# Float16 in place of float32r for two of the 1x1 convolutions of the last stage

### Which function is being tuned?

```python
# layer 0: project, clip, quantize to 8 bits, project back
im = relu(x) as [C, N*H*W];  mn = mean(im, axis=1);  im = im - mn
p = clip(u.T @ im, -cv, cv)
scale = 255 / (max(p) - min(p))              # by row
p = round((p - min(p)) * scale) / scale + min(p)
y = u @ p;  y = y - mean(y, axis=1) + mn
# layer 1: attention over channels, by sample
z = relu(bn(w_conv1 @ y))                    # 256 -> 256
d = relu(bn(w_dr @ z + b_dr))                # 256 -> 128
cov = (d - mean) @ (d - mean).T / (H*W)
r = einsum(w_row, bn(cov)) + b_row
att = sigmoid(w_fc @ r + b_fc)
out = y * att
```

### Which lines change?

The q of the last stage becomes float16, as do the two parts of both weights. For this, each output row of ud and w is multiplied by 128 over its sum of magnitudes (for ud) or by s_h, the scale of z that the readout applied until now (for w). The factors lie one to a partition and are needed along the free axis, so they are put on diagonals and spread by a matmul with ones. The readout of z loses its scale; that of y multiplies by att times the inverse row scale. The code of the matmuls is unchanged.

```diff
@@ -106,15 +106,17 @@
         wdrg_t = wdrg_t.rearrange("p (k o) -> p k o", k=K)
         wfc_t = wfc_t.rearrange("p (j k o) -> p j k o", j=J, k=K)
         nb = nb.rearrange("p (g o) -> p g o", g=G)
-        udh = sb("udh", [P, K, C], F32R)
-        udl = sb("udl", [P, K, C], F32R)
-        wh = sb("wh", [P, K, C], F32R)
-        wl = sb("wl", [P, K, C], F32R)
+        udh = sb("udh", [P, K, C], F16)
+        udl = sb("udl", [P, K, C], F16)
+        wh = sb("wh", [P, K, C], F16)
+        wl = sb("wl", [P, K, C], F16)
         vh = sb("vh", [P, K, P], F16)
         vl = sb("vl", [P, K, P], F16)
         wr = sb("wr", [P, J, P])
         s_h = sb("s_h", [P, K])
         s_inv = sb("s_inv", [P, K])
+        s_y = sb("s_y", [P, K])
+        scale_cy = sb("scale_cy", [P, K, 2])
         small = sb("small", [P, 8, K])
         mq, bh, abs_bh, t_d, t_inv, tb_d, abs_bd, row_scale = (small[:, n] for n in range(8))
 
...
@@ -365,15 +368,19 @@
 
             ud32, w32, v32 = u_t, w1u_t, wdrg_t
             absw, absv = w1_sb, wdr_sb[:].rearrange("p (k o) -> p k o", k=K)
+            absu = u_sb
             diags = wfc_sb[:, 0, 0:3 * P].rearrange("p (n c) -> p n c", n=3)
+            row_diags = wfc_sb[:, 1].rearrange("p (n c) -> p n c", n=2 * K)
+            scaled_u = u_sb
             shift_ps = ps("shift_ps", [P, BANK], b)
             spread_ps = ps("spread_ps", [P, BANK], b)
-            shift, sum_w, plain_bh, sum_v = (shift_ps[:, n * K:(n + 1) * K] for n in range(4))
+            shift, sum_w, plain_bh, sum_v, sum_u = (shift_ps[:, n * K:(n + 1) * K] for n in range(5))
             u_ps = ps("u_ps", [P, K, C], b)
             w1_ps = ps("w1_ps", [P, K, C], b)
             w1u_ps = ps("w1u_ps", [P, K, C], b)
             wdr_ps = ps("wdr_ps", [P, BANK], b)
             wfc_ps = ps("wfc_ps", [P, J, K, P], b)
+            rows_ps = u_ps
             block = b.enter_context(nc.Block())
 
             @block.sync
@@ -445,12 +452,18 @@
                 last.then_inc(turned, 1)
                 pe.wait_ge(abs_done, 1)
                 for m in range(K):
-                    for weights, column, out_sums in ((absw, ones[:, 0:1], sum_w), (w1g_t, None, plain_bh)):
+                    for weights, column, out_sums in ((absw, ones[:, 0:1], sum_w), (w1g_t, None, plain_bh),
+                                                      (absu, ones[:, 0:1], sum_u)):
                         for k in range(K):
                             last = nc.tensor.matmul(out_sums[:, m:m + 1], weights[:, k, m * P:(m + 1) * P],
                                                     mn[:, k:k + 1] if column is None else column,
                                                     start=k == 0, stop=k == K - 1)
                 last.then_inc(sums_done, 1)
+                pe.wait_ge(rows_made, 1)
+
+                nc.tensor.matmul(rows_ps.rearrange("p m o -> p (m o)"), ones[:],
+                                 row_diags.rearrange("p n c -> p (n c)"),
+                                 start=True, stop=True).then_inc(rows_spread, 1)
                 pe.wait_ge(abs_done, 2)
                 for k in range(K):
                     last = nc.tensor.matmul(sum_v[:, 0:1], absv[:, k], ones[:, 0:1], start=k == 0,
@@ -508,6 +521,7 @@
                 resident_tile(0, 0)
                 two_samples(1, (0, 0))
                 act.wait_ge(scaled_w, 1)
+                nc.scalar.activation(absu[:], ud32[:], ACT.Abs)
                 nc.scalar.activation(absw[:], w32[:], ACT.Abs).then_inc(abs_done, 1)
                 resident_tile(0, 1)
                 two_samples(2, (0, 1))
@@ -582,11 +596,6 @@
                     nc.vector.tensor_scalar(ud32[:, k], u_t[:, k], inv[:, k:k + 1], None, ALU.mult)
                     last = nc.vector.tensor_scalar(w32[:, k], w1u_t[:, k], inv[:, k:k + 1], None, ALU.mult)
                 last.then_inc(scaled_w, 1)
-                dve.wait_ge(scaled_w, 1)
-                nc.vector.tensor_copy(udh[:], ud32[:])
-                settle(nc.vector.tensor_copy(wh[:], w32[:]))
-                nc.vector.tensor_tensor(udl[:], ud32[:], udh[:].bitcast(F32), ALU.subtract)
-                nc.vector.tensor_tensor(wl[:], w32[:], wh[:].bitcast(F32), ALU.subtract)
                 resident_tile(0, 0)
                 two_samples(1)
 
@@ -600,6 +609,14 @@
                                                       op0=ALU.mult, op1=ALU.add))
                 settle(nc.vector.tensor_scalar(s_inv[:], s_inv[:], TINY, 1.0 / TOP, ALU.max, ALU.mult))
                 nc.vector.reciprocal(s_h[:], s_inv[:])
+
+                settle(nc.vector.tensor_scalar(scale_cy[:, :, 0], sum_u, TINY, 1.0 / HALF, ALU.max, ALU.mult))
+                settle(nc.vector.reciprocal(s_y[:], scale_cy[:, :, 0]))
+                for n, v in enumerate((s_h, s_y)):
+                    for m in range(K):
+                        last = nc.vector.tensor_scalar(row_diags[:, K * n + m], ident[:], v[:, m:m + 1], None,
+                                                       ALU.mult)
+                last.then_inc(rows_made, 1)
                 for k in range(K):
                     last = nc.vector.tensor_scalar(v32[:, k], wdrg_t[:, k], s_inv[:, k:k + 1], None, ALU.mult)
                 last.then_inc(scaled_v, 1)
@@ -608,6 +625,15 @@
                 resident_tile(0, 1)
                 two_samples(2)
 
+                dve.wait_ge(rows_spread, 1)
+                for k in range(K):
+                    nc.vector.tensor_tensor(w32[:, k], w32[:, k], rows_ps[:, 0], ALU.mult)
+                    last = nc.vector.tensor_tensor(scaled_u[:, k], ud32[:, k], rows_ps[:, 1], ALU.mult)
+                settle(last)
+                nc.vector.tensor_copy(wh[:], w32[:])
+                settle(nc.vector.tensor_copy(udh[:], scaled_u[:]))
+                nc.vector.tensor_tensor(wl[:], w32[:], wh[:], ALU.subtract)
+                nc.vector.tensor_tensor(udl[:], scaled_u[:], udh[:], ALU.subtract)
                 dve.wait_ge(sums_done, 2)
 
                 settle(nc.vector.scalar_tensor_tensor(out=t_inv[:, 0:1], in0=sum_v[:, 0:1], scalar=TOP,
@@ -666,14 +692,13 @@
                 return sb(name, shape, dt, stack=c_)
 
             q8 = cb("q8", [P, 2, K, M], I8)
-            qr = cb("qr", [P, 2, K, M], F32R)
+            qr = cb("qr", [P, 2, K, M], F16)
             h32 = cb("h32", [P, 2, K, BANK])
             hh = cb("hh", [P, 2, K, BANK], F16)
             hl = cb("hl", [P, 2, K, BANK], F16)
             g32 = cb("g32", [P, G, P])
             gg = cb("gg", [P, 2, G, 2 * P + 2], F16)
             yo = cb("yo", [P, 2, K, M])
-            cy = cb("cy", [P, K])
             sb_h = cb("sb_h", [P, K])
             hl_sb = cb("hl_sb", [P, P])
             a_sb = cb("a_sb", [P, P])
@@ -685,7 +710,8 @@
             r = cb("r", [P, J])
             weighted = cb("weighted", [P, K, P])
             att = cb("att", [P, K])
-            attb = cb("attb", [P, K])
+            att_cy = cb("att_cy", [P, K, 2])
+            cy = scale_cy[:, :, 1]
             z_ps = ps("z_ps", [P, K, BANK], c_)
             y_ps = ps("y_ps", [P, K, BANK], c_)
             d_ps = ps("d_ps", [P, 2, G, P], c_)
@@ -870,8 +896,7 @@
                             for m in range(K):
                                 act.wait_ge(z_done, K * g + m + 1)
                                 nc.scalar.activation(h32[:, par, m, 0:w], z_ps[:, m, 0:w], ACT.Relu,
-                                                     scale=s_h[:, m:m + 1],
-                                                     bias=sb_h[:, m:m + 1]).then_inc(z_read, 1)
+                                                         bias=sb_h[:, m:m + 1]).then_inc(z_read, 1)
                             act.wait_ge(z_read, K * (g + 1))
 
                             wait_from(act, d_done, g - 1)
@@ -888,8 +913,8 @@
                             last.then_inc(att_done, 1)
                             act.wait_ge(att_done, n)
                             for m in range(K):
-                                last = nc.scalar.activation(attb[:, m:m + 1], att[:, m:m + 1], ACT.Copy,
-                                                            scale=cy[:, m:m + 1])
+                                last = nc.scalar.activation(att_cy[:, m], scale_cy[:, m], ACT.Copy,
+                                                            scale=att[:, m:m + 1])
                             last.then_inc(attb_done, 1)
                             act.wait_ge(attb_done, n)
 
@@ -899,8 +924,8 @@
                             for m in range(K):
                                 act.wait_ge(y_done, K * o + m + 1)
                                 nc.scalar.activation(yo[:, slot, m, columns(c)], y_ps[:, m, 0:widths[c]],
-                                                     ACT.Identity, scale=att[:, m:m + 1],
-                                                     bias=attb[:, m:m + 1]).then_inc(y_free, 1)
+                                                     ACT.Identity, scale=att_cy[:, m, 0:1],
```

(4 more changed lines are left out.)

### Where does the old version spend its time?

The page is one execution under the profiler, slowest core; times in us unless marked ns, Lnnn a source line. Parts: engine busy times, 40 slices in busy tenths (PEclk is TensorE's granted clock), DMA queues, the critical chain, the costliest instruction groups (busy, mean ns, idle before and its releaser), DMA issues.

```text
span 2073.7 us, 39111 instructions
## 1 busy us (share of the span) xinstructions
PE 1748.1 (84%) x13384; PEld 1586.6 (77%) x13384; DVE 1603.7 (77%) x2709; ACT 1535.3 (74%) x2025; POOL 460.3 (22%) x135
## 2 busy tenths in 40 slices
PE   8999999999900000089999999999999999999998
PEld 8999999999900000068888888888888888888887
DVE  6888888888878889877777777777777777777774
ACT  7777777777688987557777777777777777777776
POOL 7888888888600000000000000000000000000000
PEclk9999999999955555599999999999999999999999
DMA  9999989989698999702132231313223131231314
GB/s 333 375 328 359 376 310 374 374 315 371 260 360 339 391 384 426 327 25 94 78 148 84 105 128 77 155 77 132 101 81 151 77 153 79 108 124 77 155 64 187
DMA packets 95806, 438.59 MB, mean 211 GB/s; under 512 B 8481, under 2 KB 9633, under 8 KB 80673
## 3 DMA queue, kind: packets, MB, share of 16 engines
q1 hardware_dynamic: 95776, 438.21, 55.2%
HBM read 219.82 MB, written 218.37 MB: 211 GB/s over the span
## 4 chain that ended last, share of the span: by engine, by line
PE 55%; DVE 2%; ACT 0%; DMA 0%; issue 0%
PE y_ps L841 18%; PE z_ps L791 17%; PE d_ps L821 14%; PE cov_ps L805 5%; DVE hl L967 1%; PE ch_ps L849 1%; PE ch_ps L831 0%; DVE g L953 0%; PE ch_ps L832 0%; DVE gg L961 0%; DVE gg L959 0%; PE cov_ps L808 0%; DMA q<-q_scratch 0%; ACT yo L901 0%; DVE qr L920 0%
## 5 line engine op out<-in xcount | busy, mean ns | idle before, releaser
L267 POOL TENSOR_TENSOR xl<-xs,xh 128x1568 fp32r<-128x1568 f32 x128 | 459.4, 3590 | 97.4 <-ACT xh L227 97.4
L901 ACT ACTIVATE yo<-y_ps,attb,att 128x512 f32<-128x512 f32 (+2 forms) x448 | 316.6, 723 | 159.2 <-PE y_ps L841 147.2
L872 ACT ACTIVATE h<-z_ps,sb_h,s_h 128x512 f32<-128x512 f32 (+2 forms) x448 | 317.3, 724 | 85.2 <-PE z_ps L791 72.4
L841 PE MATMUL y_ps<-qr,udh 128*128 128x512 f32 (+2 forms) x896 | 347.8, 390 | 2.0 <-ACT yo L901 1.8
L953 DVE SCALAR_TENSOR_TENSOR g<-d_ps,late 128x512 f32<-128x512 f32 (+1 forms) x224 | 141.8, 633 | 247.4 <-PE d_ps L821 247.4
L791 PE MATMUL z_ps<-qr,wh 128*128 128x512 f32 (+2 forms) x896 | 331.6, 372 | 1.2 <-DVE qr L920 1.2
L791 PE MATMUL z_ps<-qr,wl 128*128 128x512 f32 (+2 forms) x896 | 328.2, 368 | 0.0
L841 PE MATMUL y_ps<-qr,udl 128*128 128x512 f32 (+2 forms) x896 | 327.5, 367 | 0.0
L227 ACT ACTIVATE xh<-xs 128x1568 fp32r<-128x1568 f32 x128 | 194.1, 1517 | 139.9 <-PE pp L284 139.8
L821 PE MATMUL d_ps<-vh,hh 128*128 128x128 f16 (+1 forms) x1600 | 282.2, 220 | 4.0 <-DVE hl L967 4.0
L821 PE MATMUL d_ps<-vh,hl 128*128 128x128 f16 (+1 forms) x1600 | 281.1, 219 | 0.0
(11 more groups left out here) (153 smaller groups left out, 3304.7 us busy)
## 6 DMA issues: line engine op xcount, KB each, us to landing
xs<-in_x_dram SPq DMA_DIRECT2D x128, 784.0 KB, 6.7
out_dram<-yo SPq DMA_DIRECT2D x31, 3136.0 KB, 9.2
pt<-p_scratch SPq DMA_DIRECT2D x56, 1568.0 KB, 9.3
p_scratch<-po_low SPq DMA_DIRECT2D x56, 784.0 KB, 7.6
p_scratch<-late SPq DMA_DIRECT2D x56, 784.0 KB, 7.7
q<-q_scratch SPq DMA_DIRECT2D x32, 784.0 KB, 5.0
q_scratch<-qt SPq DMA_DIRECT2D x28, 784.0 KB, 10.8
q_scratch<-q_res SPq DMA_DIRECT2D x8, 392.0 KB, 8.0
```

Source lines behind the costliest of these rows:

```text
L267: nc.gpsimd.tensor_tensor(xl[:, k % 2], xs[:, k], xh[:, k % 2].bitcast(F32), ALU.subtract).then_inc(split_done, 1)
L841: last = nc.tensor.matmul(y_ps[:, m, 0:widths[c]], part[:, k, m * P:(m + 1) * P], qr[:, slot, k, columns(c)], start=k == 0 and part is udh ...
L872: nc.scalar.activation(h32[:, par, m, 0:w], z_ps[:, m, 0:w], ACT.Relu, scale=s_h[:, m:m + 1], bias=sb_h[:, m:m + 1]).then_inc(z_read, 1)
L901: nc.scalar.activation(yo[:, slot, m, columns(c)], y_ps[:, m, 0:widths[c]], ACT.Identity, scale=att[:, m:m + 1], bias=attb[:, m:m + 1]).th ...
```

### How long did it take before?

| | before |
|---|---|
| median time | 2085.18 us (2083.72 to 2085.76) |
| span of the profiled execution | 2073.7 us |
| TensorE matmul busy | 1748.1 us (84%) |
| VectorE busy | 1603.7 us (77%) |
| ScalarE busy | 1535.3 us (74%) |
| y matmuls, high and low | 347.8 and 327.5 us, 896 each |
| z matmuls, high and low | 331.6 and 328.2 us, 896 each |

### What happened to the run time?

New time over old: 0.9726, so faster.

The changed kernel takes 2025.98 us (median of four runs, 2025.46 to 2026.78); the kernel before, run four times beside it, takes 2084.45 us (2076.10 to 2085.76). The ratio is 0.9726, with a 95% interval of 0.9703 to 0.975: 2.7% faster, 58.5 us by the medians.

What follows compares the result with a forecast made beforehand. The prediction took TensorE, busy 36.50 of 36.50 us, as the last stage's only limit. From 2085 us it took 69 us for closer matmuls and added 3 us of preparation: 2019 us, predicted as 2020 us, range 2000 to 2045.

Steps and rivals of the forecast that it cites:

- The spacing: Last stage, z and y matmuls: float16 keeps 3 ns over its columns, saving 1.6 us a sample.
- The lesser saving: Last stage, alternative: 56.5 ns is a slope of 0.44 ns a column; only some 39 us saved; no chance given.
- The late second matmul: Last stage, second y matmul behind the float16 group: gives back 0.08 us in seven chunks, 0.55 us a sample.
- VectorE and ScalarE, at 27 us, stay below the 34 us of the new period: Last stage: both engines, working 27 us a sample, stay below the new period and do not limit it.
- 32 samples at the new pace: Last stage, all its samples: 2.15 us less for each, 69 us in all.
- The preparation: Middle stage: row sums, diagonals, spread matmul and rescaling, a few small VectorE operations once; 3 us allowed.
- The clock: Last stage: denser float16 loses the granted clock; a tenth at 1.2 GHz adds 117 us, near 2135 us; slower overall: 0.03.

### Why was the prediction right, and where it was off?

The prediction was 2020 us within 2000 to 2045, and 2026 us came out, against 2084.5 us before. The main cause of the gain is the one it named: with float16 operands the matmuls of z and y start closer together, in a stage in which TensorE was busy all the time. With the operand types alone put back to float32r, and all the new preparation and both new readouts kept, the kernel took 2085.9 us, 1.0017 times the kernel before, and 36.59 us a sample in place of 34.60 us.

- **The spacing.** The prediction took the 3 ns that float16 matmuls of 128 columns spend above their columns at 2.4 GHz to be a fixed cost, and forecast 216, 163 and 136 ns for 512, 384 and 320 columns. Measured: 216, 162 to 163 and 136 ns. The lesser saving, by a slope of 0.44 ns a column (226 ns for 512 columns), is ruled out. The Trainium skill, page "TensorE: Matmul & The Clock Gate", section "Wait — 56ns, not 53.3ns?", states the columns over 2.4 GHz plus about 2.5 ns at the full clock, 215.7 ns for 512 columns; the trace agrees, with 216 ns.
- **The late second matmul.** Behind the float16 group of d, the second y matmul of 384 columns came 260 ns after the first, where 176 ns is the rule. The prediction gave all of that 0.08 us back; the pause did vanish. But the first y matmul now starts 56 ns after the last one of d, where it started 28 ns after it before, and behind the small attention matmuls it starts 0.08 us later. Averaged over four samples by start times, z and y fell from 23.6 to 21.2 us a sample, 2.4 us (2.15 were forecast), and these later starts took back 0.2 us. That the two cancel to the forecast of 2.15 us is luck.
- **The step that failed: "VectorE and ScalarE, at 27 us, stay below the 34 us of the new period".** The busy times are right, 27.15 us for VectorE and 25.74 us for ScalarE in 34.60 us, but a busy share does not show a chain. Once per sample, where y has 320 and z 384 columns, TensorE now gets from one d to the next in 2.9 us, and VectorE, which starts 0.2 us after TensorE has gone on from the first d, has 3.0 us of work in a row between them: scaling g, casting it, subtracting, and then the low part of h that d needs. So d starts 0.36 us after the last covariance matmul there, where 0.03 to 0.10 is the rule, and the way from the covariance to d costs 0.27 us a sample more than before (0.60 against 0.34 us). The covariance matmuls themselves got 0.08 us shorter, so 0.19 us of it shows in the pace. With the subtraction for the low part of g left out, the wait was gone and the pace went from 34.60 to 34.25 us; with three of the four attention products left out, it stayed at 34.60 us.
- **32 samples at the new pace.** The pace went from 36.56 to 34.60 us, so 30 intervals brought 58.8 us. The first sample has no y, and its chunks come every 4.63 us in both kernels, set by VectorE's chain; it gained 0.3 us. The last piece gained 1.2 us. The last stage is 60.2 us shorter, where the prediction had 69 us: this is the term that was mis-sized. Of the shortfall, 5.7 us come from the pace (1.96 us a sample gained, not 2.15, by the wait above), 1.9 us from the first sample and about 1 us from the last piece.
- **The preparation.** 3 us were allowed for the row sums, diagonals and rescaling. The kernel with only the types put back began its last stage 3.3 us later than the kernel before, in traces in which both take 18.9 us for a pair of samples of the middle stage.
- **The clock.** The way to a slower kernel was a loss of the granted clock under denser matmuls. It did not come: the granted clock is 1.00, the level of 2.4 GHz, from 950 to 1986 us, and 0.97 over the first 55 us of the last stage, as it was in the kernel before.

The sum as measured: -60.2 + 3.3 = -56.9 us. The medians of four runs each are 58.5 us apart; against the median of 19 later runs of the kernel before (2082.2 us) it is 56.2 us, and between two traces that both have the slow middle stage 55.4 us. The differences lie within the spread of the kernel before, 12.6 us.

### What carries over to other kernels?

Where an engine is busy all the time, price a change of type by the distance between starts, and take it from rows of the same kernel: here 128-column float16 matmuls gave the spacing of 512-column ones to the nanosecond. Then, for every step of the loop, compare the longest chain through the other engines with the new, shorter time between its two ends: here the shortest step waited for VectorE although VectorE works only 27.15 of 34.60 us. A stage that fills without its usual work can have a limit of its own: here the first sample, without y, gained 0.3 us where the others gained 1.96.

### What did the hardware show beyond that?

- float32r matmuls are 231 to 235 ns apart for 512 columns, 176 ns for 384 and 147 ns for 320, so some 0.43 to 0.45 ns for each further column; float16 ones are 216, 162 and 136 ns apart. A weight load takes 189 ns in float32r and 98 ns in float16. The 147 ns lie below the 189 ns of a load, so the loads alone do not set the spacing of float32r; what does was not tried further.
- The middle stage has two patterns under one program: pairs of samples of 18.9 us, with waits of 0.6 to 0.9 us for a store of q, or of 20.3 to 21.1 us, with waits of 1.7 to 2.8 us. It moves the time by about 7 us: the first readout of z is at 884.2 or 891.1 us in the kernel before, and at 888.0 or 894.8 us with the new preparation. That is some 7 of the 12.6 us over which the kernel before scatters (2075.4 to 2088.0 us in 19 runs). What picks the pattern is open.
- Without its scale read from SBUF, the readout of z takes 688 instead of 777 ns for 512 columns, 40 us of ScalarE's busy time in all (317.3 to 277.5 us), and none of it shows in the time: with this readout kept and the operand types put back the kernel took 3.7 us more than the kernel before. The Trainium skill, page "ScalarE: Activation LUTs", section "What ACT_TABLE_LOAD costs", gives about 93 ns for each such pointer operand; the trace has 89 ns.
